# Unit loads of one partition each, and the first half of the inverses stored in two quarters

## The edit

A unit load now covers one partition (one head and one half of one sequence, 32 KB) instead of the four heads of a half: eight loads for each sequence instead of two. `units_out` stores each half of the inverses as two quarters of four chunks, with four transfers of half the size for each. Of the first half, each quarter has its own semaphore; the loads for the recurrence's first quarter follow when the first has gone out, those for its second when the second has, and only then is the second half stored.

```diff
--- before.py
+++ after.py
@@ -1324,14 +1324,16 @@
             def load_units(i, par):
 
                 sp.wait_ge(stored[par], 16 * 6 * (i // 2 + 1))
-                for half in range(2):
-                    far = d["a"][i, :, half * T // 2:(half + 1) * T // 2].rearrange("(h i) t -> h i t", h=GH)
-                    sp.dma_start(units[i * 2 * GH + half:(i + 1) * 2 * GH:2].rearrange("p (i t) -> p i t", i=CHUNK), far).then_inc(s.units_loaded, 16)
+                for h in range(GH):
+                    for half in range(2):
+                        row = i * 2 * GH + 2 * h + half
+                        far = d["a"][i, h * CHUNK:(h + 1) * CHUNK, half * T // 2:(half + 1) * T // 2]
+                        sp.dma_start(units[row:row + 1].rearrange("p (i t) -> p i t", i=CHUNK), far.unsqueeze(0)).then_inc(s.units_loaded, 16)
             sp.dma_start(weights[:], k.io["d_w"]).then_inc(s.taps_here, 16)
             sp.dma_start(taps[:], k.io["d_taps"]).then_inc(s.taps_here, 16)
             sp.dma_start(taps_kv[:], k.io["d_taps_kv"]).then_inc(s.taps_here, 16)
             unrolled(k.seqs, [(3, lambda i: store(i, i % 2)), (4, lambda i: load_units(i, i % 2))])
-            sp.wait_ge(s.units_loaded, 16 * 2 * k.seqs)
+            sp.wait_ge(s.units_loaded, 16 * 2 * GH * k.seqs)
     ph.close()
 
 
@@ -1351,7 +1353,7 @@
         [s[c][n] for c in range(CHAINS)] for n in range(len(per_chain))]
     loaded = [[s[c][len(per_chain) + 2 * j] for j in range(RING)] for c in range(CHAINS)]
     stored = [[s[c][len(per_chain) + 2 * j + 1] for j in range(RING)] for c in range(CHAINS)]
-    si = ph.signals("zeroed ones products updates pool_products pool_updates first_stored rest_stored early_zeroed early_here")
+    si = ph.signals("zeroed ones products updates pool_products pool_updates first_stored second_stored rest_stored early_zeroed early_here")
     U = seqs * GH * 2
     HALF = CHUNKS // 2
     POOLED = 2
@@ -1398,9 +1400,12 @@
 
     def units_out(eng, half, sem):
 
-        for h in range(GH):
-            far = d["inverseT"][:, h * CHUNK:(h + 1) * CHUNK, half * T // 2:(half + 1) * T // 2]
-            eng.dma_start(far, inv[h * 2 + half::2 * GH].rearrange("p i n j -> p i (n j)")).then_inc(sem, 16)
+        for part in range(2):
+            chunks = slice(part * HALF // 2, (part + 1) * HALF // 2)
+            first = half * T // 2 + part * T // 4
+            for h in range(GH):
+                far = d["inverseT"][:, h * CHUNK:(h + 1) * CHUNK, first:first + T // 4]
+                eng.dma_start(far, inv[h * 2 + half::2 * GH, :, chunks].rearrange("p i n j -> p i (n j)")).then_inc(sem[part], 16)
 
     def product_of(c, chunks, t):
 
@@ -1440,14 +1445,15 @@
                 load_inputs(0, c, 0)
             sp.wait_ge(si.updates, LAST)
             sp.wait_ge(si.pool_updates, LAST)
-            units_out(sp, 0, si.first_stored)
+            units_out(sp, 0, (si.first_stored, si.second_stored))
             sp.wait_ge(si.first_stored, 16 * GH)
             for c in range(CHAINS):
                 load_inverse(0, c, 0)
-            units_out(sp, 1, si.rest_stored)
+            sp.wait_ge(si.second_stored, 16 * GH)
             for c in range(CHAINS):
                 load_inverse(0, c, 1)
-            sp.wait_ge(si.rest_stored, 16 * GH)
+            units_out(sp, 1, (si.rest_stored, si.rest_stored))
+            sp.wait_ge(si.rest_stored, 2 * 16 * GH)
             for c in range(CHAINS):
                 load_inputs(0, c, 1)
             sp.wait_ge(si.early_zeroed, 1)
```

## The program it belongs to

```python
tril_strict = jnp.tril(jnp.ones((CHUNK, CHUNK), bool), -1)
A = jnp.where(tril_strict, kb @ jnp.swapaxes(k, -1, -2), 0.0)
inv = solve_triangular(eye + A, jnp.broadcast_to(eye, A.shape), lower=True)
u = inv @ v
w = inv @ kb
...
def step(S, xs):
    q_i, k_i, u_i, w_i = xs
    attn = jnp.where(tril, q_i @ jnp.swapaxes(k_i, -1, -2), 0.0)
    u_adj = u_i - w_i @ S
    o_i = q_i @ S + attn @ u_adj
    S = S + jnp.swapaxes(k_i, -1, -2) @ u_adj
    return (S, o_i)
S, o = jax.lax.scan(step, S0, (qs, ks, us, ws))
```

## The kernel as it stood

| | |
|---|---|
| time, median of 3 runs | 5546.9 us (5534.71 to 5550.75) |
| the profiled execution: its own time, its span | 5556.41 us, 5554.6 us |
| mean granted TensorE clock, share of full speed | 0.86 |
| busy: TensorE, VectorE, ScalarE, GpSimd | 79%, 68%, 43%, 32% of the span |
| hardware DMA queue | 211071 packets, 197.26 MB, 15.2% of 16 engines |
| `delta_inputs` stores and unit loads (L1322, L1329) | issued from 1408.6 to 1653.0 us |
| triangular solve (L1413, L1419) | 1669.6 to 1783.9 us |
| inverses stored (L1403) | issued from 1784.0 to 1805.6 us |

### One profiled run, no edit

One profiled execution on the slowest core, in us unless ns is written; L12 is line 12 of the kernel. 1 busy time (PEld: TensorE's weight loads), 2 busy tenths in 40 slices (PEclk: granted clock), 3 DMA queues, 4 the chain that ended last, 5 costly groups with the idle time before them and its releaser, 6 DMA issues. The chain is left out here.

```text
span 5554.6 us, 106990 instructions
## 1 busy us (share of the span) xinstructions
PE 4405.6 (79%) x37817; PEld 2716.0 (49%) x37817; DVE 3765.4 (68%) x10127; ACT 2399.3 (43%) x4553; POOL 1769.5 (32%) x2312
## 2 busy tenths in 40 slices
PE   5799999688860886766956479888665999898999
PEld 3122222366430874445834334444344677676777
DVE  7688888576878334776867567777486555585554
ACT  3488878511430124442022256666422444333444
POOL 3455444211438000111135334443254111172110
PEclk9699999889985557566978779999788999998999
DMA  1222231000341643110000132332000000000000
GB/s 55 50 55 49 45 54 38 1 2 6 133 145 40 167 96 81 34 40 6 1 0 0 20 56 56 59 60 50 22 0 0 1 0 0 1 1 5 10 8 10
DMA packets 211466, 202.43 MB, mean 36 GB/s; under 512 B 26195, under 2 KB 189263, under 8 KB 210431
## 3 DMA queue, kind: packets, MB, share of 16 engines
q1 hardware_dynamic: 211071, 197.26, 15.2%
HBM read 118.95 MB, written 72.88 MB: 35 GB/s over the span
## 5 line engine op out<-in xcount | busy, mean ns | idle before, releaser
L556 DVE TENSOR_REDUCE rotary_maxima<-rotary_ps_s 128x1 f32<-128x512 f32 x1024 | 644.3, 683 | 118.2 <-PE rotary_ps_s L722 116.2
L797 ACT ACTIVATE rotary_probs<-rotary_ps_s 128x512 f32<-128x512 f32 x1024 | 552.5, 597 | 128.7 <-PE rotary_ps_s L736 125.8
L2237 DVE SCALAR_TENSOR_TENSOR x<-moe_ps_out,moe_weights,x 128x128 f32 (+1 forms) x1024 | 286.3, 344 | 462.8 <-PE moe_ps_out L2278 434.8
L553 DVE CUSTOM_DVE_ANT_0 alibi_masked<-alibi_ps_s,alibi_added_mask 128x128 f32<-128x128 f32 (+3 forms) x1024 | 450.1, 487 | 208.3 <-PE alibi_ps_s L722 201.3
L2278 PEld LDWEIGHTS moe_ps_out<-w_last_moe_w,moe_hidden 128*128 128x128 f32 x4096 | 495.3, 192 | 109.0 <-issue 81.9
L2327 ACT ACTIVATE moe_hidden<-moe_ps_hidden,w_last_moe_b 128x512 f32<-128x512 f32 x512 | 345.2, 687 | 363.6 <-PE moe_ps_hidden L2265 352.0
L2278 PE MATMUL moe_ps_out<-w_last_moe_w,moe_hidden 128*128 128x128 f32 x4096 | 500.6, 275 | 0.0
L2265 PE MATMUL moe_ps_hidden<-moe_z,w_last_moe_w 128*128 128x512 f32 x1024 | 491.8, 603 | 0.0
L797 ACT ACTIVATE alibi_probs<-alibi_ps_s 128x512 f32<-128x512 f32 (+3 forms) x1024 | 394.2, 440 | 201.6 <-PE alibi_ps_s L744 196.1
L2113 PE MATMUL fp_ps_gate<-fp_gate,fp_normedT 128*128 128x352 f32 x256 | 142.5, 649 | 188.3 <-DVE fp_hidden L2069 160.7
L722 PE MATMUL rotary_ps_s<-rotary_k_stack,rotary_q_stack 64*128 64x512 bf16 x1024 | 251.0, 404 | 50.7 <-DMA rotary_k_stack<-rotary_parts 25.8
(11 more groups left out here) (496 smaller groups left out, 10243.9 us busy)
## 6 DMA issues: line engine op xcount, KB each, us to landing
rotary_parts<-rotary_part SPq DMA_DIRECT2D x96, 128.0 KB, 2.1
rotary_q_stack<-rotary_parts SPq DMA_DIRECT2D x192, 64.0 KB
rotary_k_stack<-rotary_parts SPq DMA_DIRECT2D x192, 64.0 KB
convolve_bands<-in_filters SPq DMA_DIRECT2D x192, 64.0 KB, 2.6
alibi_parts<-alibi_part SPq DMA_DIRECT2D x96, 128.0 KB, 2.3
alibi_q_stack<-alibi_parts SPq DMA_DIRECT2D x192, 64.0 KB
alibi_k_stack<-alibi_parts SPq DMA_DIRECT2D x192, 64.0 KB
delta_kq<-convolved SPq DMA_DIRECT2D x16, 512.0 KB, 3.6
```

The costliest lines, as they stand in the source:

```text
L553: v.tensor_tensor_reduce(masked[u % 4][:, 0:keys_of(blk)], scores, added_mask[:, T - keys_of(blk):], 1.0, -3e38, ALU.add, ALU.max, to).the ...
L556: v.tensor_reduce(to, scores, AXIS.X, ALU.max).then_inc(s.max_made, 1)
L797: nc.scalar.activation(probs[u % 8][:, 0:T - lo], ps_s2[(j - 2 + u) % 3][:, 0:T - lo], ACT.Exp).then_inc(s.exp_made, 1)
L2237: v.scalar_tensor_tensor(xb, ps_out[e % 2][:, b:b + 1, :], weights[par][:, b, e:e + 1], xb, ALU.mult, ALU.add).then_inc(s.added, 1)
```

## Expected

Transfers were taken to bound two stretches while compute engines stand still: about 4.7 us gained in the `delta_inputs` tail, zero at the inverses, together some 5 of 5546.9 us. Forecast 5542 us, range 5531 to 5551.

## Measured

Change in run time: +0.43%.

The changed kernel is slower: a median of 5573.68 us against 5549.81 us, ratio 1.0043 with a 95% interval of 1.0032 to 1.0055, so some 24 us (18 to 30), or 0.4%. The profiled execution took 5574.72 us, its span is 5572.9 us.

A forecast was written before the change was run, and what follows sets the result against it.

The forecast's parts named there:

- could use all sixteen: Tail of `delta_inputs`: one-partition loads cut by 32 rows use sixteen engines, not four; 8.9 us shrinks to about 2.2.
- the issue: Tail of `delta_inputs`: 16 issues instead of four at 0.45 us each, 7.3 us instead of 5.3, so 2.0 more.
- the loads inside the stage: Unit loads of `delta_inputs` before its tail: the prediction gave them no term, pricing the new loads only in the tail.
- The rival that the prediction named: Unit loads: one partition runs on a single engine, loads end some 80 us late, kernel about 5630 us; slower: chance 0.08.
- The inverses: Stores and loads of inverses before the recurrence: quarters may start loads earlier but cost issue; 4 us lost to 4 gained, called zero.

## Looking back

### Why the prediction was wrong

The forecast was no difference that can be told: about 5 us gained in the tail of `delta_inputs`, where the last unit loads land, and nothing at the inverses. Measured were some 24 us lost (5573.68 against 5549.81 us, ratio 1.0043, interval 1.0032 to 1.0055).

**The main cause: the new order of the unit loads sends all sixteen transfer engines to neighbouring partitions one after the other, and those act as if they shared one way into SBUF.** With the changed unit loads alone the kernel took 5584.09 us (ratio 1.0046, interval 1.0027 to 1.0065), so they carry the whole loss. The eight units of a sequence lie on eight partitions. Loaded 0 to 7, one at a time, a sequence's 256 KB took 12.8 us from first issue to last landing in the changed kernel, against 9.3 for two loads of four partitions, each of every second partition. With the same one-partition loads in the order 0, 4, 1, 5, 2, 6, 3, 7 they took 9.0, and the whole kernel 5549.76 us against 5555.7 for the kernel before (ratio 0.9993, interval 0.9975 to 1.0012). Of the profile's 20 us, 15.2 were lost inside the delta stage and 6.9 in its tail, and 2.1 gained at the inverses.

The Trainium skill's page SBUF — State Buffer (section Door 1: The DMA port swizzle) puts four consecutive partitions on one port. The trace agrees: alternating between the first and the last four removed the loss, and loaded 0 to 7 the first half of the landing signals had come after 11 us and the second half within 2 us more, a change of pace after as many signals as four loads give. From the page's 16 ports and 435 GB/s an estimate is 27 GB/s for one port; a sequence's 256 KB, whose data begin to move some 3 us after the first issue, came at about 26 GB/s (256 KB in the remaining 10 us). That it is the way into SBUF and not the order of the reads from DRAM, which changed with it, is argued from this and not shown by a run of its own.

**The step that failed: a load of one partition "could use all sixteen" engines, so the tail would shrink from 8.9 to 2.2 us and gain 4.7.** The tail grew by 6.9 us instead (25.1 against 18.2). The first half held: the small end-of-transfer packets count sixteen engines for each load. The second half read the tail of before, with 0.28 of the engines busy and 53 GB/s moved, as a limit of four engines, and did not ask where the bytes go. With sixteen engines the last load landed 10.2 us after the last issue, against 9.4 before (the forecast's 8.9). Whether four engines were the limit before is open too: 53 GB/s is also about twice the 26 of one way, and each load then wrote to both groups of four.

**The term that was mis-sized: the issue.** 0.45 us for a load was taken from other loads on the same queue. A one-partition load took 0.74 us on average and the last sixteen 11.38, where 7.3 were counted. Even without the crowding this alone eats most of the gain. With the loads in turn the last one landed 2.7 us after the last issue, near the 2.2 forecast, but the issues took 6.1 us longer than before: from first issue to last landing the last two sequences took 14.1 us against 14.7 before, and the tail 17.6 against 18.2.

**The term put at nothing without a reason: the loads inside the stage.** The prediction priced the new loads in the tail alone, yet 15.2 us, more than twice the tail's loss, were lost where the other sequences are computed. With the loads crowded, five fetches of 16 KB of code beside them took 3.1 to 4.2 us and a sixth 2.4, where all others in the stage took 0.9 to 1.4 and those of the kernel before 0.9 to 1.8. TensorE's stops without a visible cause rose from 14.2 to 31.7 us over the stage. With one-partition loads kept to the middle sequences, where a loop runs and almost nothing is fetched, the loads were as slow (12.8 us) and the kernel was not slower (5544.09 us, ratio 0.9989, interval 0.9972 to 1.0007). That TensorE waits for the fetch is read from the times: in the traces of the kernel before, the changed one and four variants, 46 of 48 such stops end 1.2 to 1.6 us after a 16 KB fetch has landed, long or short. The other two, at the end of the stage in the two kernels with crowded loads throughout, end 3.4 and 3.7 us after one, and their cause is open.

The Trainium skill's page DMA: Bandwidth & Descriptors (section Back-pressure in remote DMA) says of transfers between cores that a saturated SBUF port stalls the source engine's other queues too. Here transfers of one core, into its own SBUF, went with the like on the queue that carries code (3.1 to 4.2 us for a fetch); that a stalled write held the fetch up was not seen as such.

**The rival that the prediction named** for a slower time, that a one-partition load runs on a single engine, did not happen: each load ran on sixteen. Its price would not add up either, since 20 us against 16 in each of sixteen sequences are 64 us late and not 80.

**The inverses came out as placed**, between 4 us lost and 4 gained: the quarters alone gave 5549.48 us (ratio 0.9994, interval 0.9975 to 1.0013), the recurrence starting 2 us sooner in the trace. Eight stores of half the size issued in 9.0 us, not the 11.5 that were feared.

Open: whether the groups that share a way are of exactly four. The change of pace after four loads points to it, but only one other order was run, and in the last two sequences, loaded back to back, the slow pace lasts beyond the fourth load. Open as well: whether four engines would be enough to fill one such way, which was not tried.

### What to carry to other kernels

Here, sixteen transfer engines on a load gained nothing while they wrote to neighbouring partitions: look at which partitions are in flight together, and when single partitions are loaded, try an order that takes distant ones in turn. A slow load that nothing waits for still cost time here where TensorE ran written-out code, so look for stops with no visible cause and compare the instruction queue's time, packet for packet. And compare two traces stretch by stretch from a common start: here the untouched parts moved by 8 and 10 us in opposite directions, nearly half of the effect.

### What the runs showed of the hardware that was not expected

- Loads on sixteen engines each, into neighbouring partitions one after the other, moved less than loads on four engines each into every second partition: 256 KB landed in 12.8 us against 9.3, and in 9.0 when the same sixteen-engine loads went in turn to the first and the last four partitions.
- A one-partition load of 32 rows of 1 KB took 0.74 us of its queue to issue, in both orders of the loads; one of four partitions and four times the bytes 1.15.
- A fetch of 16 KB of code took 3.1 to 4.2 us beside the crowded loads, against 0.9 to 1.8 in the kernel before, and TensorE's stops ended 1.2 to 1.6 us after such a fetch had landed, in 46 of 48 cases.
